# A two-layer attention and expert kernel: second attention without its loop, first loads issued one stage earlier, clears cut into pieces

### Which function is being tuned?

```python
x = L0_attn_x                                            # [4, 1024, 128]
h = _layernorm(x) * (1 + ca) + sa
x = x + ga * _L0_attn_ref(h, ...)                        # 16 heads of 8, five sines per score, sigmoid
h = _layernorm(x) * (1 + cb) + sb
x = x + gb * _L0_ffn_ref(h, ...)                         # 16 experts, one per token, at most 256 tokens each
...
h = _layernorm(x) * (1 + ca) + sa                        # second layer, its own modulation
x = x + ga * _L1_attn_ref(h, ...)
...
def _L1_attn_ref(x, wq, wk, wv, wo):                     # 16 heads of 64, causal
    q = jnp.einsum('bsd,hed->bhse', x, wq)
    k = jnp.einsum('bsd,hed->bhse', x, wk)
    v = jnp.einsum('bsd,hed->bhse', x, wv)
    scores = jnp.einsum('bhse,bhte->bhst', q, k) / scale
    scores = jnp.where(causal_mask, NEG, scores)
    weights = jax.nn.softmax(scores, axis=-1)
    heads = jnp.einsum('bhst,bhte->bhse', weights, v)
    return concat @ wo.T
```

### What does the change do?

The loops of the second attention are replaced, on all five engines, by the same steps written out for all eight pairs, with constant semaphore counts. At the end of `stage_mix0`, SyncE waits for the scatter and issues the loads of the first three experts' rows; at the end of `stage_experts0` it waits for that scatter and issues the loads of the first two sequences' results. Their buffers are allocated further out for this: `yg` now shares a buffer with `kp` and the first half of `pr`. The clears in `stage_merge0` are cut into pieces of 1024 columns.

```diff
@@ stage_mix0, SyncE, at its end
             sp.wait_ge(w_in, 32 * (E0 + 1))
+            sp.wait_ge(rows_out, 16 * NT)
+            for e in range(FIRST_ROWS):
+                load_rows(sp, g, e)
...
+FIRST_ROWS = 3
+
+
+def load_rows(sp, g, e):
+
+    sp.dma_start(g.rows[:, e, :, :], g.ROWS[CAP * e:CAP * (e + 1)].rearrange("(k p) d -> p k d", p=P)).then_inc(g.rows_in[e], 16)
+
+
+def load_y(sp, g, b):
+
+    sp.dma_start(g.yg[:, TB * b:TB * (b + 1), :], g.OUT[L * b:L * (b + 1)].rearrange("(t p) d -> p t d", p=P)).then_inc(g.y_in[b], 16)
...
@@ stage_experts0
         def _(sp):
-            for e in range(E0):
-                sp.dma_start(rows[:, e, :, :], ROWS[e]).then_inc(rows_in[e], 16)
+            for e in range(FIRST_ROWS, E0):
+                load_rows(sp, g, e)
+            sp.wait_ge(y_out, 16 * NB * E0)
+            for b in range(2):
+                load_y(sp, g, b)
...
@@ stage_merge0
         def _(sp):
-            for b in range(B):
-                sp.dma_start(yg[:, TB * b:TB * (b + 1), :],
-                             g.OUT[L * b:L * (b + 1)].rearrange("(t p) d -> p t d", p=P)).then_inc(y_in[b], 16)
-                if b == 0:
-                    sp.dma_start(g.wqkv[:], g.src["wqkv1"][0]).then_inc(wqkv_in, 16)
+            sp.dma_start(g.wqkv[:], g.src["wqkv1"][0]).then_inc(wqkv_in, 16)
+            for b in range(2, B):
+                load_y(sp, g, b)
...
             nc.gpsimd.memset(g.vt[:, 1, :, :], 0.0).then_inc(zeroed, 1)
-            nc.gpsimd.memset(g.pT[0][:], 0.0).then_inc(zeroed, 1)
-            nc.gpsimd.memset(g.pT[1][:], 0.0).then_inc(zeroed, 1)
-            nc.gpsimd.memset(g.pr[:, 2:4, :, :], 0.0).then_inc(zeroed, 1)
-            nc.gpsimd.memset(g.yT[:], 0.0).then_inc(zeroed, 1)
+            for hh in range(2):
+                for j in range(0, 4, 2):
+                    nc.gpsimd.memset(g.pT[0][:, hh, j:j + 2, :], 0.0).then_inc(zeroed, 1)
+            for hh in range(2):
+                for j in range(0, TB, 2):
+                    nc.gpsimd.memset(g.pT[1][:, hh, j:j + 2, :], 0.0).then_inc(zeroed, 1)
+            for k in (2, 3):
+                for hh in range(2):
+                    nc.gpsimd.memset(g.pr[:, k, hh, :], 0.0).then_inc(zeroed, 1)
+            for k in range(0, T, L):
+                nc.gpsimd.memset(g.yT[:, k:k + L], 0.0).then_inc(zeroed, 1)
             nc.gpsimd.memset(g.cT[:], 0.0).then_inc(zeroed, 1)
             nc.gpsimd.memset(g.wo1[:], 0.0).then_inc(zeroed, 1)
-            pool.wait_ge(zeroed, 7)
+            pool.wait_ge(zeroed, 23)
...
@@ stage_attention1, TensorE; SyncE, ScalarE, GpSimd and VectorE in the same way
-            with pe.Fori(0, HP // ROUND) as r:
-                for u in range(ROUND):
-                    i = r * ROUND + u
-                    for t in range(STEPS):
-                        scores(i, t)
-                        turn(i, t, 0)
...
+            for i in range(HP):
+                for t in range(STEPS):
+                    scores(i, t)
+                    turn(i, t, 0)
...
@@ build
-            g.kp = cm.enter_context(nc.sbuf_tensor("kp", [P, 2, 6, L], BF16))
-            room = g.kp[:].rearrange("p a b n -> p (a b n)").bitcast(F32)
+            g.pr = cm.enter_context(nc.sbuf_tensor("pr", [P, 4, 2, L], F32))
+            room = g.pr[:].rearrange("p a b n -> p (a b n)")
+            g.kp = room[:, 0:6 * L].bitcast(BF16).rearrange("p (a b n) -> p a b n", a=2, b=6)
+            g.obuf = room[:, 6 * L:7 * L].rearrange("p (w n) -> p w n", w=2)
+            g.yg = room[:, 0:T].rearrange("p (t d) -> p t d", d=D)
+            g.y_in = [nc.alloc_semaphore("y_in%d" % b) for b in range(B)]
...
+                g.rows = c1.enter_context(nc.sbuf_tensor("rows", [P, E0, CAP // P, D + 1], F32))
+                g.rows_in = sems(nc, g, *["rows_in%d" % e for e in range(E0)])
```

More of the change, by code:

```diff
@@ L558, in stage_scores0 @@
         wt = sb("wt", [P, 2, 2, QB])
-        obuf = sb("obuf", [P, 2, QB])
+        obuf = g.obuf
         credit = sb("credit", [P, 10])
@@ L1135, in sb @@
             return ctx.enter_context(nc.sbuf_tensor(n, s, dt))
-        rows, rowsT = sb("rows", [P, E0, NB, D + 1]), sb("rowsT", [P, 2, CAP])
+        rows, rowsT = g.rows, sb("rowsT", [P, 2, CAP])
         hid, yT, y = sb("hid", [P, 2, NK, CAP]), sb("yTe", [P, 2, CAP]), sb("y", [P, E0, NB, D])
@@ L1144, in stage_experts0 @@
             nc, g, *["e_" + s for s in ("turned", "rows_moved", "hid_mm", "hid_done", "v_mm", "v_moved", "back", "y_moved", "y_out")])
-        rows_in = sems(nc, g, *["e_rows_in%d" % e for e in range(E0)])
+        rows_in = g.rows_in
         block = ctx.enter_context(nc.Block())
-        ROWS = g.ROWS[0:E0 * CAP].rearrange("(e k p) d -> e p k d", e=E0, p=P)
         @block.sync
         def _(sp):
-            for e in range(E0):
-                sp.dma_start(rows[:, e, :, :], ROWS[e]).then_inc(rows_in[e], 16)
+            for e in range(FIRST_ROWS, E0):
[3 more added lines that the diff above has]
+                load_y(sp, g, b)
         @block.tensor
@@ L1259, in sb @@
             return ctx.enter_context(nc.sbuf_tensor(n, s, dt))
-        yg, hn = g.pr[:, 0:2].rearrange("p a h (t d) -> p (a h t) d", d=D), sb("hn1", [P, 2, TB, D])
+        yg, hn = g.yg, sb("hn1", [P, 2, TB, D])
         st, mv, sd = sb("jst", [P, NT, 6]), sb("jmv", [P, NT, 2]), sb("jsd", [P, 4, NT])
@@ L1267, in stage_merge0 @@
                                         "moved", "wqkv_in", "zeroed", "projected", "taken", "o_cleared", "const_in")])
-        y_in = sems(nc, g, *["j_y_in%d" % b for b in range(B)])
+        y_in = g.y_in
         block = ctx.enter_context(nc.Block())
@@ L1401, in _ @@
                 if c == 5:
-                    pe.wait_ge(zeroed, 2)
+                    pe.wait_ge(zeroed, 5)
                     for lo in (0, HD1):
@@ L1416, in stage_attention1 @@
     NX = STEPS // 4
-    ROUND = 4
     def step(t):
@@ L1485, in _ @@
         def _(sp):
-            with sp.Fori(0, HP // ROUND) as r:
-                for u in range(ROUND):
-                    i = r * ROUND + u
[L1489 to L1492, removed]
+            for i in range(HP):
+                sp.wait_ge(side_mm, i * STEPS + (PRE + 9))
+                sp.dma_start(wo[:], g.src["wo1"][i]).then_inc(wo_in, 16)
+                sp.wait_ge(side_mm, i * STEPS + (PRE + 24))
+                sp.dma_start(wqkv[:], g.src["wqkv1"][i + 1]).then_inc(wqkv_in, 16)
             tail = ((g.tail["wr"][:], g.src["wr1"]), (g.tail["gub"][:], g.src["gub1"]),
@@ L1592, in turn_h @@
                 last.then_inc(turned_h, 1)
-            with pe.Fori(0, HP // ROUND) as r:
-                for u in range(ROUND):
-                    i = r * ROUND + u
-                    for t in range(STEPS):
-                        scores(i, t)
-                        turn(i, t, 0)
[L1600 to L1607, removed]
+            for i in range(HP):
+                for t in range(STEPS):
+                    scores(i, t)
+                    turn(i, t, 0)
+                    if t % 4 == 0:
+                        add_heads(i, t, t)
+                    else:
+                        next_batch(i, t)
+                    turn(i, t, 1)
+                    value(i, t)
+                    turn(i, t, 2)
+                    turn(i, t, 3)
             for t in range(6):
@@ L1647, in _ @@
             nc.scalar.activation(credit[:, 11:12], credit[:, 0:1], ACT.Exp).then_inc(loaded, 1)
[L1648 to L1668, removed]
@@ new lines, in _ @@
+            for i in range(HP):
+                for t in range(STEPS):
+                    b, q = step(t)
+                    W = P * (q + 1)
+                    act.wait_ge(turned, i * PER + (first_chunk(t - 1) + UC))
+                    for hh in range(2):
+                        act.wait_ge(shift, i * (2 * STEPS) + (2 * t + hh + 1))
+                        if q >= 4:
+                            src = ps_s[:, hh, :, :].rearrange("p a n -> p (a n)")[:, 0:W]
+                        else:
+                            src = ps_s[:, hh, t % 2, 0:W]
+                        nc.scalar.activation(pr[:, t % NP, hh, 0:W], src, ACT.Exp, bias=nb[:, t % NP, hh:hh + 1],
+                                             accum_out=rs[:, t % NP, hh:hh + 1]).then_inc(exped, 1)
+                    if t % 4:
+                        act.wait_ge(side_mm, i * STEPS + (PRE + t + 1))
+                        take_projection(b + 1, SLOT[t % TB]).then_inc(side_done, 1)
+                    if chunks[(t - LAG) % STEPS] > ACT_CHUNK:
+                        move_third(i, t)
@@ L1690, in _ @@
         def _(pool):
[L1691 to L1699, removed]
+            for i in range(HP):
+                for t in range(STEPS):
+                    W = P * (t % TB + 1)
+                    for hh in range(2):
+                        pool.wait_ge(inverse, i * (2 * STEPS) + (2 * t + hh + 1))
+                        nc.gpsimd.tensor_tensor(pr[:, t % NP, hh, 0:W], pr[:, t % NP, hh, 0:W],
```

(46 more changed lines are left out.)

### What did one profiled run look like?

How to read it: one execution, slowest core, us unless ns; L and a number is a source line. 1 busy time by engine, 2 the same in 40 slices (tenths; PEclk the granted TensorE clock), 3 DMA queues, 4 the chain that set the end, 5 groups by cost and what they waited for, 6 DMA issues and landing times. The chain is left out here.

```text
span 4594.6 us, 93687 instructions
## 1 busy us (share of the span) xinstructions
PE 4205.0 (92%) x31701; PEld 1762.2 (38%) x31701; DVE 3941.9 (86%) x4506; ACT 3679.5 (80%) x4726; POOL 721.6 (16%) x727
## 2 busy tenths in 40 slices
PE   5999999999999999999999999876999999999998
PEld 2333333333333333333333333363555555555555
DVE  6999999999999999999999999845666666666677
ACT  6999999999999999999999999624444444444465
POOL 0100000000000000000000000044444445444400
PEclk7999999999999999999999999778999999999999
DMA  6201011011010110110101101311000000000000
GB/s 231 97 32 40 31 36 38 29 40 34 33 40 30 37 38 29 40 33 33 40 30 37 37 30 57 109 49 27 3 3 2 3 4 3 4 2 3 17 8 12
DMA packets 75956, 160.79 MB, mean 35 GB/s; under 512 B 14237, under 2 KB 35965, under 8 KB 68833
## 3 DMA queue, kind: packets, MB, share of 16 engines
q1 hardware_dynamic: 73734, 154.44, 10.1%
q0 software_dynamic: 2048, 4.21, 0.3%
HBM read 124.71 MB, written 38.04 MB: 35 GB/s over the span
## 5 line engine op out<-in xcount | busy, mean ns | idle before, releaser
L715 ACT ACTIVATE wave<-ps_steps 128x1024 f32<-128x1024 f32 x2560 | 2485.9, 1447 | 2.5 <-PE ps_steps L671 2.5
L751 DVE SCALAR_TENSOR_TENSOR acc<-wave,acur,acc 128x2048 f32<-128x2048 f32 x1024 | 2410.2, 2354 | 49.4 <-ACT wave L715 13.4
L671 PE MATMUL ps_steps<-mrow,kneg 52*128 52x512 bf16 x5120 | 992.6, 384 | 59.7 <-ACT wave L715 50.9
L671 PE MATMUL ps_steps<-qst,kneg 52*128 52x512 bf16 x5120 | 971.9, 376 | 0.0
L671 PE MATMUL ps_steps<-mrow,kst 52*128 52x512 bf16 x5120 | 971.8, 376 | 0.0
L671 PE MATMUL ps_steps<-qst,kst 52*128 52x512 bf16 x5120 | 971.8, 376 | 0.0
L1662 ACT ACTIVATE pr<-ps_s,nb 128x640 f32<-128x640 f32 (+7 forms) x512 | 375.6, 738 | 536.8 <-DVE nb L1716 535.4
L1698 POOL TENSOR_TENSOR pr<-pr,ri 128x640 f32<-128x640 f32 (+7 forms) x512 | 577.6, 1147 | 631.3 <-DVE ri L1721 630.3
L1716 DVE TENSOR_REDUCE nb<-ps_s 128x1 f32<-128x640 f32 (+7 forms) x512 | 364.1, 753 | 335.0 <-PE ps_s L1542 335.0
L671 PEld LDWEIGHTS ps_steps<-mrow,kneg 52*128 52x128 bf16 x5120 | 245.4, 93 | 1044.5 <-ACT wave L715 1015.6
L703 ACT ACTIVATE wt<-acc 128x2048 f32<-128x2048 f32 x257 | 601.4, 2340 | 3.1 <-DVE acc L751 3.1
(11 more groups left out here) (280 smaller groups left out, 2882.0 us busy)
## 6 DMA issues: line engine op xcount, KB each, us to landing
qst<-qs SPq DMA_DIRECT2D x128, 240.0 KB
qst<-qs SPq DMA_DIRECT2D x128, 160.0 KB
qs<-qp SPq DMA_DIRECT2D x20, 768.0 KB, 6.8
qst<-qs SPq DMA_DIRECT2D x128, 80.0 KB
w<-in_w SPq DMA_DIRECT2D x32, 256.0 KB
ks<-kp SPq DMA_DIRECT2D x4, 1536.0 KB, 10.1
kst<-ks SPq DMA_DIRECT2D x128, 48.0 KB
kneg<-ks SPq DMA_DIRECT2D x128, 48.0 KB
```

The source lines that it names most:

```text
L671: last = nc.tensor.matmul(ps[:, slot[m], a, :], k, q, start=start, stop=stop, skip_group_check=True)
L715: nc.scalar.activation(wave[:, f, qh, :, :], ps[:, slot[m], :, :], ACT.Sin, scale=TURN).then_inc(sines, 1)
L751: nc.vector.scalar_tensor_tensor(out=total, in0=wave[:, f], scalar=acur[:, w, f:f + 1], in1=total, op0=ALU.mult, op1=ALU.add).then_inc(sum ...
```

### How long did it take before?

| what | value |
|---|---|
| median of three runs | 4595.02 us (4591.1 to 4595.79) |
| the profiled execution's own time | 4596.46 us |
| its span in the profile | 4594.6 us |
| TensorE busy | 4205.0 us (92%) |
| VectorE busy | 3941.9 us (86%) |
| ScalarE busy | 3679.5 us (80%) |
| GpSimd busy | 721.6 us (16%) |
| mean granted TensorE clock | 0.975 |

### What was predicted before the run?

It took TensorE to hold the second attention and VectorE to be the merge's chain. Branch 5.6, early results 3.1, early rows 1.0 and shorter clears 1.0 sum to 10.7 us off 4595.0: 4584.3 us, range 4578 to 4591.

### Did it help?

New time over old: 0.9979, so close to no change.

| | before | after |
|---|---|---|
| median | 4594.73 us (4589.8 to 4596.82, 14 runs) | 4585.06 us (4583.55 to 4586.72, 14 runs) |
| the profiled execution's span | 4594.6 us | 4583.2 us |
| instructions in the span | 93687 | 90070 |
| mean granted TensorE clock | 0.975 | 0.977 |

The ratio is 0.9979, with a 95% interval of 0.9972 to 0.9987: 9.7 us off, with 6 to 13 us inside the interval.

A forecast was written before the change was run, and what follows sets the result against it.

The forecast's parts named there:

- The branch: Second attention: the pair crossing the loop's only backward branch takes 152.86 us, not 147.22 us; written out flat, 5.6 us gained.
- The longer program should cost nothing: Second attention: flat code keeps 147.22 us a pair, as the first pass through the loop body, straight new code, did.
- The early results at 3.1 us: Merge: issuing the first result load a stage ahead hides 4.5 us, less SyncE's later barrier arrival; 3.1 us gained.
- the cut clears at 1.0 us: Merge: VectorE's operation on 8 columns took 1.14 us beside a long clear; shorter clears give back about 1 us.
- SyncE's issues ahead of the barrier: Before merge and experts: SyncE reaches the barrier later by 1.0 to 1.6 us and 1.4 us; experts keep about 1.0 us.
- No other stage changes: Rest of the kernel: nothing gained or lost outside the second attention, the merge and the experts' opening.
- The risk named for the other side: Second attention: straight code outruns instruction fetching; four stalls like the branch's 3.4 us make about 4603 us; slower had 0.04.

### Why was the prediction right in its sum, and where its steps were wrong?

The forecast was 4584.3 us, 10.7 us off; measured are 4585.06 us and 9.7 us off. The gain has four parts. The merge stage, from the last scatter of the experts' results to TensorE's first scores, takes 40.7 us instead of 45.6 us, 4.9 us less, by the early result loads and the cut clears together; this is the main cause. The experts open 2.3 us earlier by the early row loads. In the second attention, writing it out without its loop gains 5.6 us at the branch and gives 4.2 us of it back in longer pairs of heads. A last 1.2 us comes from the start of the attention. The sum was close by luck: errors of its terms made up for each other: the second attention was counted 4.2 us too high, and the merge, the experts and the start of the attention together 3.3 us too low.

- **The branch, put at 5.6 us: that part held.** SyncE loads the output weights `wo` once for each pair of heads, and around the loop's one backward branch the interval between two of these loads was 152.86 us instead of 147.22 us. Written out flat there is no such interval; in the full change with the order of two of ScalarE's waits swapped, seven intervals sum to 1030.4 us instead of 1036.2 us. The size is that of one trace: two other kernels that still have the loop crossed the branch in 152.16 and 152.31 us, a cost of 5.0 to 5.1 us, with the granted clock at 0.50 for less time.
- **"The longer program should cost nothing": wrong, and the largest miss in one step.** Six of the seven intervals grew from 147.22 to 147.78 us and one to 148.04 us, 4.2 us in all. With the attention alone written out flat and nothing else changed, the pairs were as long and the kernel took 4594.42 us, beside 4594.72 us before. The argument looked only at the fetching of code, and there it holds. What changed was the place of a wait. With constants instead of register values, ScalarE's exponential has one of its two waits moved to an instruction in front of it, and it was the one for VectorE's maximum, which comes last. The exponential started 0.06 us later in every step, and where TensorE waits for it this lengthened the step. With the order of the two waits swapped in the full change and nothing else, the intervals were 147.20 us and the kernel took 4581.16 us. The Trainium skill says in "Perfetto Trace Analysis", under "Identifying Dependency Chains", that an instruction that waits on multiple engines may have semaphore instructions inserted ahead of it; this one waits on VectorE and TensorE, and the records here show one inserted, and 0.063 us from it to the exponential.
- **The early results at 3.1 us and the cut clears at 1.0 us, as two terms to be added: wrong.** The prediction let VectorE start as soon as its first results had landed, and took 1 us beside for shorter clears. With the early loads and whole clears the merge took 45.55 us, with the clears in pieces alone 45.29 us, before 45.59 us and with both 40.71 us. Beginning 4.4 us earlier, VectorE reaches its first operation on 8 columns when GpSimd's clear of 8192 columns has only begun, and this operation takes 5.54 us, until the clear ends. Its 1.14 us in the kernel before was the mere end of the same block: it ended at 3128.70 us and the clear at 3128.67 us, since the late load had hidden the rest. The two terms' sum, 4.1 us, lay near the 4.9 us by luck, and whoever had dropped the clears as a trifle would have lost all of it.
- **SyncE's issues ahead of the barrier, put at 1.0 to 1.6 us of loss for the results and 1.4 us for the rows: wrong.** All engines meet at a barrier between two stages, and the prediction let SyncE's transfers, issued ahead of it, hold it up. From the last scatter to the opening of the merge it takes 6.7 us in both kernels. GpSimd has a drain instruction of 2.7 us there after its scatters have landed, while SyncE's two issues end within 1.0 us; ahead of the experts the drain is as long and SyncE's three issues take 1.4 us. So the experts gained 2.3 us, not 1.0 us, and VectorE's first operation in the merge was freed by 4.4 us, not 3.1 us.
- **"No other stage changes": 1.2 us missed.** From the first scores to the first load of `wo` the three kernels with cut clears take 40.45 to 40.55 us and the four with whole ones 41.5 to 41.9 us, each in one trace. With whole clears the granted clock stays at 0.50 until 5.4 to 6.3 us after the first scores, with cut clears until 3.0 to 4.7 us. That it goes with the clears is what the traces show; why, and whether chance has a part in it as at the branch, was not tried.

The risk named for the other side, stalls in fetching the straight code, did not come: with the waits swapped, the flat intervals are as short as the loop's. Its price was also not worked out rightly: four stalls of 3.4 us on top of 4584.3 us make 4597.9 us, and four of the branch's whole 5.6 us make 4606.7 us, not 4603 us.

### What carries over to other kernels?

Before you add two gains on one chain, ask what the chain meets next if only the first is had: an earlier start may run into something that the old wait covered, and a short operation that is a little too long beside another engine's long one is the visible end of it. When a loop is written out, compare not only the branch but the distance between two dependent instructions on each engine, and write the wait that is met last where it stays on the working instruction; here that was the first of the two. Transfers issued ahead of a barrier are free as long as another engine holds the barrier longer.

### What did the runs show of the hardware?

- VectorE's `tensor_scalar` on 128x8 f32 took 5.54 us beside a GpSimd clear of 128x8192, with the time shown as busy and not as idle; beside pieces of 128x1024 it took 0.58 to 0.88 us, and 0.17 us with no clear.
- A wait moved to an instruction of its own ahead of a ScalarE activation costs 0.06 us if it is the last to be met, and nothing that shows in the pairs if it has long been met.
- One backward branch of a loop on all engines cost 5.6 us in one trace, with 3.4 us of stop and then TensorE at a granted clock of 0.50 for 4.9 us, and 5.0 to 5.1 us in two others.
- GpSimd's drain at the end of a stage with scatters took 2.66 to 2.68 us in the kernel before and in the full change.
